# A chain of four spectral blocks and an MLP: other orders of work at the ends and beginnings of the stages

## Chip, cores and metric

The kernel runs on one core of a Trainium2 chip. The metric is device time in microseconds (us) from start to end of one execution. All arithmetic is fp32.

## What is computed

The reference passes an image batch x of shape (2, 64, 64, 384) through four residual blocks of the same kind. In each, the channels are split in 8 blocks of 48:

```python
xf = rfft2(x)                              # over the 64 x 64 pixels
h  = act(xf @ w1 + b1)                     # complex, one 48 x 48 matrix per channel block
y  = shrink(h @ w2 + b2)                   # complex; softshrink in layers 0, 2 and 3
x  = irfft2(y) + x
```

Layers 0, 2 and 3 have ReLU and softshrink. Layer 1 has GELU, keeps only 32 of the 64 row frequencies, takes its input through a LayerNorm over the 384 channels, and is followed by a second LayerNorm and an MLP with 1536 hidden units on each of the 8192 pixels:

```python
h = afno2d(layer_norm(x)) + x
m = gelu(layer_norm(h) @ mlp_w1 + b1) @ mlp_w2 + b2 + h
```

## The kernel before

A *block* g (0 to 31) is one layer's 48 channels: g = 0 to 7 is layer 0, 8 to 15 layer 1, 16 to 31 layers 2 and 3. Two blocks share a residual buffer `xs` (three buffers, filled and stored by SyncE's DMA queue). Each block goes through six steps on PE, each with its PSUM bank, and each emptied by another engine:

- f1 (L504) transforms along the columns, from `xn`, a ring of 6 chunks of 8 channels x 64 rows, turned so that channels come first; a call takes two chunks, a block three calls. In layers 0, 2 and 3 GpSimd turns the chunks (`turn`, L1170). The result is scaled into `z` (ScalarE L729; in the first block of a stage half of it by VectorE, L915).
- f2 (L523) transforms along the rows, emptied into `zf` by ScalarE (L749); m1 (L537) is the first complex matrix, emptied into `h` by ScalarE (L772); m2 (L555, in layer 1 L565) the second. Per block these go in 9 groups t (4 in layer 1). m2 is emptied by VectorE: a clamp (L928) and four subtractions into `u` (L934), which is the softshrink; in layer 1 copies (L939).
- f5 (L586), six calls per block, is the inverse along one axis, emptied into `v` by ScalarE (L792). It needs the whole of `u`. f6 (L602), eight calls of 8 image rows, is the inverse along the other; VectorE adds it to `xs` (L959, `f6`).

There is no scheduler. Each engine's program writes its order out by hand in a function `spectral(first, last)`, which is called once for each of the three *segments* (stages) g = 0 to 7, 8 to 15 and 16 to 31; the MLP stands between the second and the third. Inside a segment block g + 1's f1 and block g - 1's f5, and block g - 2's f6, are interleaved with block g's groups. At the end of a segment nothing of a next block is left to interleave: what is left is the last f6 of block g - 1, the last m2, and the f5 and f6 of the last block. Calls of one kind that reuse a PSUM bank wait until it is emptied; `drains` and `row_bank` say which f6 calls alternate between two banks.

**From layer 0 to 1.** The LayerNorm needs mean and variance of every pixel over all 384 channels. VectorE takes them from `xs` with BN_STATS (L971), one instruction per image row, after each added residual of an odd block (96 channels) and, for the last two blocks 6 and 7, after each alone (48 channels); it then merges the five entries of a row with BN_AGGR (L976), which reads 30 numbers. GpSimd (`root`, L1186 to L1191) makes the reciprocal root (`pow`, L1189) and a shift per 8 rows, and ScalarE (`normalise_row`, L738) normalises the 64 rows of layer 1's first block, one instruction each, before PE's first f1 of that layer. The other blocks of layer 1 are normalised by VectorE (`centre`, L991 and L993).

**From layer 1 to the MLP.** VectorE takes the statistics of the first 512 pixels (L1052, L1056) after the third of the last block's eight f6 sums and normalises them (L1062) after the eighth. PE transposes (L660), ScalarE scales and shifts (L857), and VectorE splits each of three pieces into a high and a low part (`split_input`, L1069 and L1071), after which the first products of the MLP (L675) start. GpSimd adds the second bias to the skip input `xm` (`root2`, L1202), behind the normalisation alone; every later tile of 512 pixels is prepared the same way while the one before it is multiplied.

**From the MLP to layer 2 (and at the program's start).** ScalarE copies the last rows of the result into `xs` (L898), GpSimd turns six chunks, PE runs three f1 calls. The first and the third f1 call share a bank pair (`LEAD_BANKS`), and the second waits until ScalarE has emptied the first.

## Time and profile before

| | us |
|---|---|
| three runs | 2076.89, 2077.69 (median), 2084.58 |
| the profiled execution, its own time | 2080.81 |
| its span, first to last record | 2079.0 |
| PE busy in the span | 1934.2 (93%), granted clock 0.976 |
| VectorE (DVE) / ScalarE (ACT) / GpSimd (POOL) busy | 1175.1 / 1011.0 / 434.7 |
| MLP, first product to last sum | 643.9 to 1468.0 |

PE is TensorE, whose busy time counts overlapping matmuls; SPq is SyncE's DMA queue. In the chain of waits each piece is what the next one waited for. The first segment ends at about 362, the second at about 643, the third with the program; these four points, with the program's start, are where the change acts.

### The profile page before, as it was taken

Reading aid. Unit: us, or ns where it says so; the run is one execution under the profiler, and the core shown is the slowest. Engines: PE = TensorE matmul, PEld = TensorE weight load, DVE = VectorE, ACT = ScalarE, POOL = GpSimd, SP = SyncE. Lnnn points to the kernel's source line nnn. Section 1 sums busy time; section 2 is a strip of 40 time slices with the busy share of each in tenths; the row PEclk is TensorE's granted clock in tenths of the full one; section 3 lists DMA queues with packets and bytes.
Section 4 is the critical chain, followed back from the end, with each engine's and each line's share of the span. In section 5 each row is a group of like instructions: output and inputs, shape, how many; then the busy total and the mean of one; then the engine's idle time right before and its main releaser. Section 6 shows DMA issues by size and latency. Waiting matters only on the chain.

```text
span 2079.0 us, 68971 instructions
## 1 busy us (share of the span) xinstructions
PE 1934.2 (93%) x31104; PEld 1581.3 (76%) x31104; DVE 1175.1 (57%) x2480; ACT 1011.0 (49%) x1644; POOL 434.7 (21%) x425
## 2 busy tenths in 40 slices
PE   5999995698998999999999999999899999999997
PEld 4777672576776999999999999999677777777774
DVE  3687887987855433333333333332467667666675
ACT  3766545576753333333333333333466556655652
POOL 3212103975721000000000000000321121211200
PEclk9999996799998999999999999999999999999998
DMA  9424728307444111111111111114813555457214
GB/s 169 92 49 84 128 58 140 59 8 125 117 103 98 31 31 31 31 30 30 30 30 30 30 30 30 30 31 73 130 16 68 91 101 103 70 86 127 60 36 95
DMA packets 299701, 141.05 MB, mean 68 GB/s; under 512 B 275760, under 2 KB 298032, under 8 KB 299440
## 3 DMA queue, kind: packets, MB, share of 16 engines
q1 hardware_dynamic: 299440, 137.08, 35.9%
q8 instruction: 224, 3.67, 0.8%
q14 instruction: 37, 0.30, 0.0%
HBM read 74.14 MB, written 62.91 MB: 66 GB/s over the span
## 4 chain that ended last, share of the span: by engine, by line
PE 81%; DVE 9%; ACT 3%; issue 2%; POOL 2%; DMA 2%; SPq 1%; DVEq 0%; POOLq 0%; ACTq 0%
PE ps L690 19%; PE ps L675 19%; PE ps L523 9%; PE ps L586 8%; PE ps L537 8%; PE ps L602 7%; PE ps L555 5%; PE ps L504 4%; DVE u L934 3%; DVE st L971 2%; PE ps L565 1%; DVE xs L959 1%; PE ps L660 1%; ACT zf L749 1%; POOL xs L1180 1%
## 5 line engine op out<-in xcount | busy, mean ns | idle before, releaser
L1083 DVE TENSOR_TENSOR gl<-g,gh 128x512 fp32r<-128x512 f32 x192 | 156.8, 817 | 476.4 <-ACT gh L869 476.4
L934 DVE TENSOR_TENSOR u<-ps,clamp 64x192 f32<-64x192 f32 (+1 forms) x864 | 377.0, 436 | 27.7
L866 ACT ACTIVATE g<-ps,colp 128x512 f32<-128x512 f32 x192 | 132.3, 689 | 529.4 <-PE ps L675 529.4
L523 PEld LDWEIGHTS ps<-const,z 128*48 128x48 f32 x8384 | 266.6, 124 | 117.2 <-issue 107.2
L729 ACT ACTIVATE z<-ps 64x512 f32<-64x512 f32 x366 | 234.6, 641 | 113.4 <-PE ps L504 106.6
L523 PE MATMUL ps<-const,z 128*48 128x64 f32 (+1 forms) x8384 | 271.5, 217 | 14.0 <-issue 9.0
L1170 POOL COPY xn<-xs 128x512 f32<-128x512 f32 x144 | 151.2, 1088 | 552.7 <-PE ps L504 364.3
L690 PE MATMUL ps<-w2h,gh 128*128 128x384 f32 x768 | 261.8, 341 | 0.0
L690 PE MATMUL ps<-w2h,gl 128*128 128x384 f32 x768 | 258.5, 337 | 0.0
L690 PE MATMUL ps<-w2l,gh 128*128 128x384 f32 x768 | 257.5, 335 | 0.0
L537 PE MATMUL ps<-zf,w 112*64 112x512 f32 (+2 forms) x992 | 248.3, 574 | 5.9 <-ACT zf L749 1.3
L602 PE MATMUL ps<-v,const 128*64 128x384 f32 x1024 | 219.0, 507 | 21.8 <-DVE xs L959 19.4
L928 DVE TENSOR_SCALAR clamp<-ps 128x384 f32<-128x384 f32 (+1 forms) x216 | 112.6, 521 | 219.3 <-PE ps L555 218.6
L586 PE MATMUL ps<-const,u 128*64 128x64 f32 x6144 | 219.4, 225 | 13.5 <-DVE u L939 6.4
L675 PE MATMUL ps<-mth,w1h 128*128 128x512 f32 x576 | 225.0, 391 | 4.0 <-DVE mtl L1071 4.0
L675 PE MATMUL ps<-mth,w1l 128*128 128x512 f32 x576 | 228.1, 396 | 0.0
L675 PE MATMUL ps<-mtl,w1h 128*128 128x512 f32 x576 | 227.8, 396 | 0.0
L772 ACT ACTIVATE h<-ps,w 113x512 f32<-113x512 f32 (+1 forms) x248 | 162.7, 656 | 122.5 <-PE ps L537 120.1
L586 PEld LDWEIGHTS ps<-const,u 128*64 128x64 f32 x6144 | 199.8, 139 | 29.1 <-ACT v L792 7.5
L749 ACT ACTIVATE zf<-ps 112x512 f32<-112x512 f32 (+1 forms) x216 | 121.3, 561 | 145.1 <-PE ps L523 144.7
L555 PE MATMUL ps<-w,h 113*64 113x96 f32 x3168 | 173.8, 248 | 10.5 <-issue 6.2
L602 PEld LDWEIGHTS ps<-v,const 128*64 128x64 f32 x1024 | 71.2, 139 | 142.8 <-issue 74.1
(70 smaller groups left out, 2516.2 us busy)
## 6 DMA issues: line engine op xcount, KB each, us to landing
after<-xs SPq DMA_DIRECT2D x96, 384.0 KB, 5.4
xs<-after SPq DMA_DIRECT2D x94, 384.0 KB, 8.9
after<-om SPq DMA_DIRECT2D x32, 384.0 KB, 4.3
out<-xs SPq DMA_DIRECT2D x32, 384.0 KB, 5.4
xm<-after SPq DMA_DIRECT2D x30, 384.0 KB, 6.3
xs<-in_x SPq DMA_DIRECT2D x24, 384.0 KB, 8.4
wstage<-in_spectral SPq DMA_DIRECT2D x16, 210.0 KB, 5.7
xs<-in_x SPq DMA_DIRECT2D x4, 768.0 KB, 11.9
```

The costliest lines, as they stand in the source:

```text
L523: mm = pe.matmul(ps[a * SIDE:a * SIDE + BLOCK, F2_BANK, n * L.kh:(n + 1) * L.kh], z[:, g % 2, slot, :], basis(col + a * SIDE, L.kh), start ...
L537: mm = pe.matmul(ps[rows, M1_BANK, 0:width], w[unit % 2][0:MIX, g % 2, rows], zf[0:MIX, n % 2, 0:width], start=True, stop=True)
L555: mm = pe.matmul(ps[b * SIDE:(b + 1) * SIDE, bank, p * PAIR:(p + 1) * PAIR], h[0:ROWS, n % 2, c * SIDE:(c + 1) * SIDE], mix[0:ROWS, g % 2, ...
L586: mm = pe.matmul(ps[a * SIDE:(a + 1) * SIDE, bank, c * SIDE:(c + 1) * SIDE], u[:, g % 2, k * CHAN + c, BATCH * a:BATCH * a + SPAN], basis( ...
L602: mm = pe.matmul(ps[a * SIDE:(a + 1) * SIDE, F6_BANKS[row_bank(g, k)], 0:ROWCHUNK * BLOCK], basis(C_D6 + a * SIDE, SIDE), v[:, g % 2, rows ...
L675: mm = pe.matmul(ps[:, MM1_BANKS[n % 2], :], a[:, at], b[r][:, k, :], start=k == 0 and m == 0, stop=k == KC - 1 and m == 2)
L690: mm = pe.matmul(ps[:, MM2_BANKS[j], 0:CHANNELS], a[:, n % 4, part], b[:, at], start=n == 0 and m == 0, stop=n == HC - 1 and m == 2)
L729: act.activation(to, data, ACT.Copy, scale=layer_of(g).forward).then_inc(z_ready, 1)
L772: act.activation(h[0:ROWS, n % 2, 0:width], ps[0:ROWS, M1_BANK, 0:width], L.act, bias=w[g // 2 % 2][0:ROWS, g % 2, READY_BIAS:W_ALL]).then ...
L934: dve.tensor_tensor(u[to, g % 2, :, start + b:start + size:BATCH], whole, limited, ALU.subtract).then_inc(u_ready, 1)
L1083: dve.tensor_tensor(gl[:, n % 4, :], g[:, n % 2, :], gh[:, n % 4, :], ALU.subtract).then_inc(g_low, 1)
L1170: pool.tensor_copy(xn[:, n % RING], channels(g, k)).then_inc(xt_ready, 1)
```

## The change

1. At the end of segments 1 and 3 VectorE empties the last two m2 groups around one f6 sum, instead of behind one and then three; PE runs one f6, m2, one f6 and then f5 and f6 in turns.
2. The statistics of block 6 are no longer taken after each of its f6 sums but in one batch of 64 BN_STATS behind the last of them. GpSimd (`merge`, 13 instructions on the freed ring `xn`) merges the six half entries of blocks 0 to 5 into one, so that BN_AGGR reads 15 numbers.
3. The last 16 of the 64 rows of block 8 are normalised by VectorE (`last_rows`: one subtraction, two multiplications); ScalarE does 48.
4. At the end of layer 1 the f6 of block 13 go three to a group and leave two groups earlier, three of block 14's go inside the last group, on two banks in turns. VectorE normalises the first MLP tile after the sixth of the last f6 sums, and GpSimd's skip addition also waits until the tile's low parts are there, in every tile.
5. At the program's start and before layer 2 the six chunks are turned by VectorE (0, 2), ScalarE (1, 3) and GpSimd (4, 5); the three first f1 calls of a segment have three bank pairs and wait for no emptying.

```diff
+def ends(g):
+    return any(g == last - 1 for _, last in SEGMENTS)
+
 def drains(g, k):
 
-    last = [b for _, b in SEGMENTS if g < b][0]
-    return g == last - 1 or g == last - 2 and k >= layer_of(g).first_rows
+    if ends(g) or ends(g + 1) and k >= layer_of(g).first_rows:
+        return True
+    return ends(g + 2) and layer_of(g).norm
...
 def row_bank(g, k):
-    return 1 if drains(g, k) and k % 2 else 0
+
+    if not drains(g, k):
+        return 0
+    return 2 - k % 2 if layer_of(g).norm else k % 2
...
+    if layer_of(g).norm and ends(g):
+        return [[(g - 2, k) for k in (0, 1, 2)], [(g - 2, k) for k in (3, 4, 5)], [(g - 2, k) for k in (6, 7)],
+                [(g - 1, k) for k in (0, 1, 2)]][t]
...
+def inverse_at(g, t):
+
+    order = [1, 1, 1, 2, 2, 2] if layer_of(g).norm and ends(g) else layer_of(g).f5_at
+    return at_slot(order, t)
...
-        F1_BANKS, M2_BANKS, F6_BANKS = (0, 1), (4, 7), (6, 0)
+        F1_BANKS, M2_BANKS, F6_BANKS = (0, 1), (4, 7), (6, 0, 1)
         F2_BANK, M1_BANK, F5_BANK = 2, 3, 5
         LAST_BANKS = (F5_BANK, M1_BANK)
-        LEAD_BANKS = (F1_BANKS, (6, 7), F1_BANKS)
+        LEAD_BANKS = (F1_BANKS, (6, 7), (4, 5))
...
+        BEFORE = 2 * (PAIRS - 1)
+        ACT_ROWS = SIDE - 2 * ROWCHUNK
...
                 if L.norm and g == BLOCKS:
-                    pe.wait_ge(rows_ready, SIDE)
+                    pe.wait_ge(rows_ready, ACT_ROWS)
+                    pe.wait_ge(rows_last, 2)
                 elif L.norm:
                     pe.wait_ge(xn_ready, chunk - CHUNKS * (BLOCKS + 1) + 1)
+                elif not leads(g):
+                    pe.wait_ge(xt_ready, turned_before(g) + 2 * k + 2)
+                elif k < 2:
+                    done = 2 if g else 0
+                    pe.wait_ge(xt_dve, done + k + 1)
+                    pe.wait_ge(xt_act, done + k + 1)
                 else:
-                    pe.wait_ge(xt_ready, chunk + 1 - (CHUNKS * BLOCKS if L.index > 1 else 0))
-
-                free = z_before(g, k - 1 if leads(g) and k == TWINS - 1 else k)
-                shared = z_shared_before(g, k - 1 if k == TWINS - 1 else 0)
+                    pe.wait_ge(xt_ready, turned_before(g) + 2)
+
+                free = z_before(g, 0 if leads(g) else k)
+                shared = z_shared_before(g)
...
+                    if g == 2 * BLOCKS:
+                        pe.wait_ge(gap_clear, 2)
...
-                        behind = at_slot(L.f5_at, t) if g > first else []
+                        behind = inverse_at(g, t) if g > first else []
+                        if L.norm and ends(g):
+                            f2(g, t)
+                            for n in range(3):
+                                for k in behind[n:n + 1]:
+                                    f5(g - 1, k)
+                                for r in rows[n:n + 1]:
+                                    f6(*r)
+                            m2(*((g, t - 1) if t else (g - 1, L.n - 1)))
+                            continue
...
-                m1(g, layer_of(g).n - 1)
-                for k in range(L.first_rows, 4):
+                m1(g, L.n - 1)
+                rows = range(3, ROWCHUNKS) if L.norm else range(L.first_rows, ROWCHUNKS)
+                for k in rows[0:1]:
                     f6(g - 1, k)
-                m2(g, layer_of(g).n - 1)
-                f6(g - 1, 4)
+                m2(g, L.n - 1)
+                for k in rows[1:2]:
+                    f6(g - 1, k)
                 for k in range(CHUNKS):
-                    if k < 3:
-                        f6(g - 1, 5 + k)
                     f5(g, k, LAST_BANKS[k % 2], 2)
+                    for r in rows[k + 2:k + 3]:
+                        f6(g - 1, r)
                 for k in range(ROWCHUNKS):
                     f6(g, k)
 
...
+            def turn_first(g, k):
+
...
+                act.activation(xn[:, (CHUNKS * g + k) % RING], channels(g, k), ACT.Copy).then_inc(xt_act, 1)
 
...
-                    for r in range(SIDE):
+                    for r in range(ACT_ROWS):
                         normalise_row(r)
+                else:
+                    for k in (1, 3):
+                        turn_first(first, k)
...
-                if L.index == 0 and (g % 2 or last):
...
+                if L.index == 0 and g % 2:
+
+                    row_statistics(g, k)
+                    if ends(g):
+
+                        if k == 0:
+                            dve.wait_ge(merged, MERGES)
                         dve.wait_ge(st_done, (STATS - 1) * SIDE + (k + 1) * ROWCHUNK)
                         for r in range(k * ROWCHUNK, (k + 1) * ROWCHUNK):
-                            dve.bn_aggr(mv[:, r, :], st[:, r].rearrange("p a b -> p (a b)")).then_inc(mv_ready, 1)
...
+            def row_statistics(g, k):
+
...
+                for r in range(k * ROWCHUNK, (k + 1) * ROWCHUNK):
+                    data = xs[buffer_of(g // 2)][:, r, :]
+                    if single:
+                        data = data[:, g % 2 * BLOCK:(g % 2 + 1) * BLOCK]
+                    dve.bn_stats(st[:, r, g - PAIRS + 1 if single else g // 2, :], data).then_inc(st_done, 1)
...
+            def last_rows():
+
+                dve.wait_ge(mv_ready, SIDE)
...
+                def part(first, last):
+                    return (xn[:, :, :, first:last].rearrange("p k c r -> p (k c) r"), [P, BLOCK, last - first])
+
+                to, size = part(ACT_ROWS, SIDE)
+                dve.tensor_tensor(to, xs[buffer_of(PAIRS)][:, ACT_ROWS:, 0:BLOCK].rearrange("p r c -> p c r"),
+                                  mv[:, ACT_ROWS:, 0].unsqueeze(1).to_broadcast(size), ALU.subtract).then_inc(centred_last, 1)
+                dve.wait_ge(centred_last, 1)
+                for n, r in enumerate(range(ACT_ROWS, SIDE, ROWCHUNK)):
+                    dve.wait_ge(root_last, n + 1)
+                    to, size = part(r, r + ROWCHUNK)
+                    dve.tensor_tensor(to, to, rstd[:, r:r + ROWCHUNK].unsqueeze(1).to_broadcast(size),
+                                      ALU.mult).then_inc(rows_last, 1)
...
+                if not norm:
+                    for k in (0, 2):
+                        turn_first(first, k)
+                if LAYER[first // BLOCKS].index == 2:
+                    dve.memset(ps[HALF:SIDE, F2_BANK, :], 0.0).then_inc(gap_clear, 1)
...
+                        late = ends(g) and L.full and t == L.n - 1
+                        if late:
+                            m2(g, t - 1)
...
-                for k in range(L.first_rows, 4):
+                rows = range(3, ROWCHUNKS) if norm else range(L.first_rows, ROWCHUNKS)
+                if norm:
+                    f6(g - 1, rows[0])
+                m2(g, L.n - 1)
+                for k in rows[1 if norm else 0:]:
                     f6(g - 1, k)
-                m2(g, layer_of(g).n - 1)
-                for k in range(4, ROWCHUNKS):
-                    f6(g - 1, k)
+                if L.index == 0:
+                    for k in range(ROWCHUNKS):
+                        row_statistics(g - 1, k)
                 for k in range(ROWCHUNKS):
                     f6(g, k)
                     if norm and k == 2:
                         dve.wait_ge(head_copied, 1)
                         statistics(0, 0)
-                if norm:
-                    normalise(0, 0)
+                    if norm and k == 5:
+                        normalise(0, 0)
+                if L.index == 0:
+                    last_rows()
...
-                if k == 0:
+                if k == (CHUNKS - 2 if leads(g) else 0):
...
+                late = k - ACT_ROWS // ROWCHUNK
+                if late >= 0:
+                    pool.wait_ge(rs_step, 3 + 3 * (k - late) + late)
+                    pool.tensor_tensor(rstd[:, at], rstd[:, at], power[:, :].to_broadcast([P, ROWCHUNK]),
+                                       ALU.pow).then_inc(root_last, 1)
+                    return
...
+            def merge():
+
+                pool.wait_ge(st_done, (PAIRS - 1) * SIDE)
+                pool.wait_ge(f1_done, TWINS * BLOCKS)
...
+                    pool.wait_ge(mt_low, KC * (r + 1) + i * (2 * KC))
                     pool.tensor_tensor(xm[:, r], xm[:, r], b2row[:, :].unsqueeze(1).to_broadcast([P, 4, CHANNELS]),
                                        ALU.add).then_inc(skip_ready, 1)
...
-                        else:
+                        elif not leads(g) or k >= CHUNKS - 2:
                             turn(g, k)
...
+            merge()
```

The order of the instructions on VectorE at the end of layer 0, before. `clamp` and `u` are m2 being emptied, `xs<-ps,xs` is an f6 sum, `x8` is the eight rows of one f6 chunk; the first two rows are group 6 of block 7:

```order
L928 TENSOR_SCALAR clamp<-ps 128x384
L934 TENSOR_TENSOR u<-ps,clamp 64x48x4 x4
L959 TENSOR_TENSOR xs<-ps,xs 128x8x48
L971 BN_STATS st<-xs 128x6 x8
L928 TENSOR_SCALAR clamp<-ps 128x288
L934 TENSOR_TENSOR u<-ps,clamp 64x48x3 x4
```

and now, from the same group on:

```order
L986 TENSOR_SCALAR clamp<-ps 128x384
L992 TENSOR_TENSOR u<-ps,clamp 64x48x4 x4
L986 TENSOR_SCALAR clamp<-ps 128x288
L992 TENSOR_TENSOR u<-ps,clamp 64x48x3 x4
L1017 TENSOR_TENSOR xs<-ps,xs 128x8x48
L986 TENSOR_SCALAR clamp<-ps 128x288
L992 TENSOR_TENSOR u<-ps,clamp 64x48x3 x4
L1017 TENSOR_TENSOR xs<-ps,xs 128x8x48 x7
L1040 BN_STATS st<-xs 128x6 x64
```

Before, the group of 288 columns (the eighth) stands behind an f6 sum and its statistics, and the ninth behind three more such pairs; now one sum stands between the two, and the seven others and all 64 statistics follow.

PE at the same place, before (`ps<-w,h` is the ninth m2, `ps<-v,const` f6 at x2 a call, `ps<-const,u` f5 at x16 a call):

```order
L602 MATMUL ps<-v,const 64x384 x6
L555 MATMUL ps<-w,h 64x96 x6
L602 MATMUL ps<-v,const 64x384 x4
L586 MATMUL ps<-const,u 64x64 x16
L602 MATMUL ps<-v,const 64x384 x2
L586 MATMUL ps<-const,u 64x64 x16
L602 MATMUL ps<-v,const 64x384 x2
L586 MATMUL ps<-const,u 64x64 x64
L602 MATMUL ps<-v,const 64x384 x16
```

and now the part up to the second f5:

```order
L637 MATMUL ps<-v,const 64x384 x2
L590 MATMUL ps<-w,h 64x96 x6
L637 MATMUL ps<-v,const 64x384 x2
L621 MATMUL ps<-const,u 64x64 x16
L637 MATMUL ps<-v,const 64x384 x2
L621 MATMUL ps<-const,u 64x64 x16
```

The pair of one f6 and one f5 goes on until the sixth f5: five f6 calls stand between the six f5 calls where two did.

VectorE from layer 1 to the MLP, now (`stat`, `counts` and `mv` are the first tile's statistics, `xh` its normalisation, `mth` and `mtl` its split):

```order
L1160 BN_STATS stat<-xm 128x6 x4
L1162 COPY counts<-stat 128x4
L1164 BN_AGGR mv<-stat 128x2 x4
L1017 TENSOR_TENSOR xs<-ps,xs 128x8x48 x3
L1170 TENSOR_SCALAR xh<-xm,mv,rstd 128x384 x4
L1017 TENSOR_TENSOR xs<-ps,xs 128x8x48 x2
L1177 CAST mth<-mt 128x512
```

Before, all five sums stood ahead of the normalisation.

## Rows read from the trace of the kernel before

**Rows 1.** Part 4 of the page, the chain that ended last: shares by engine
```profile
PE 81%; DVE 9%; ACT 3%; issue 2%; POOL 2%; DMA 2%; SPq 1%; DVEq 0%; POOLq 0%; ACTq 0%
```

**Rows 2.** The chain of waits, layer 0 to 1: start us, us, what
```profile
324.28 1.98 PE ps L586 x32
...
334.82 0.57 DVE xs L959
...
357.88 1.66 POOL rstd L1189
...
359.86 2.70 ACT xn L738 x8
...
362.60 2.03 PE ps L504 x64
```

**Rows 3.** Timeline of DVE, end of layer 0: start us, us, line, operation
```profile
316.02 0.44 DVE L928 TENSOR_SCALAR clamp<-ps 128x288 f32<-128x288 f32 x1
...
322.35 0.44 DVE L928 TENSOR_SCALAR clamp<-ps 128x288 f32<-128x288 f32 x1
...
335.41 0.98 DVE L971 BATCH_NORM_STATS2 st<-xs 128x6 f32<-128x48 f32 x8
```

**Rows 4.** The chain of waits, end of layer 3
```profile
2052.35 1.15 PE ps L586 x32
2053.50 0.65 PE ps L602 x4
...
2055.73 3.75 PE ps L586 x128
```

**Rows 5.** A window: us, PE busy (instructions), granted clock, DMA share, GB/s
```profile
326.00:328.00 2.00, 2.00 (x26) 0.55 1.32 183
```

**Rows 6.** BN_AGGR by its two lines: count, duration ns min/median/max, start times, shape
```profile
L976 DVE BATCH_NORM_AGGREGATE mv<-st x64: 231/232/292, 336.4 to 357.1; 128x2 f32<-128x30 f32 x64
...
L1056 DVE BATCH_NORM_AGGREGATE mv<-stat x64: 148/151/176, 630.3 to 1380.5; 128x2 f32<-128x6 f32 x64
```

**Rows 7.** The timeline of ACT, the 64 rows of layer 1's first block
```profile
340.41 22.14 ACT L738 ACTIVATE xn<-xs,shift,rstd 128x48 f32<-128x48 f32 x64 [6.55 <-POOL shift L1191]
```

**Rows 8.** The timeline of DVE in an MLP tile
```profile
670.67 2.46 DVE L1083 TENSOR_TENSOR gl<-g,gh 128x512 fp32r<-128x512 f32 x1 [1.47 <-ACT gh L869]
...
689.39 0.69 DVE L1071 TENSOR_TENSOR mtl<-mt,mth 128x512 fp32r<-128x512 f32 x1
...
692.89 0.69 DVE L1083 TENSOR_TENSOR gl<-g,gh 128x512 fp32r<-128x512 f32 x1 [2.33 <-ACT gh L869]
```

**Rows 9.** The timeline, MLP to layer 2
```profile
1468.66 12.07 POOL L1170 COPY xn<-xs 128x512 f32<-128x512 f32 x12 [76.73 <-ACT xs L898]
...
1470.77 1.63 PE L504 MATMUL ps<-const,xn 64*64 64x64 f32 x64 [3.38 <-issue]
...
1473.82 3.69 PE L504 MATMUL ps<-const,xn 64*64 64x64 f32 x128 [1.42 <-POOL xn L1170]
```

**Rows 10.** Window of layer 1's end: us, PE, PEld, DVE, ACT, POOL, clock
```profile
612.00:616.00 4.00, 3.41 (x47) 1.77 (x44) 3.29 (x7) 0.92 (x2) 0.00 (x0) 1.00 0.93 197
```

**Rows 11.** The timeline, layer 1 to the MLP
```profile
632.42 0.56 DVE L959 TENSOR_TENSOR xs<-ps,xs 128x384 f32<-128x384 f32 x1 [0.83 <-PE ps L602]
...
635.46 1.64 DVE L1062 TENSOR_SCALAR xh<-xm,mv,rstd 128x384 f32<-128x384 f32 x4
...
637.24 3.43 POOL L1202 TENSOR_TENSOR xm<-xm,b2row 128x1536 f32<-128x1536 f32 x1 [5.16 <-DVE xh L1062]
...
638.72 2.24 DVE L1069 CAST mth<-mt 128x512 fp32r<-128x512 f32 x1 [1.62 <-ACT mt L857]
...
641.60 0.42 DVE L1069 CAST mth<-mt 128x512 fp32r<-128x512 f32 x1
```

**Rows 12.** The chain of waits in the same tile
```profile
691.46 6.26 PE ps L690 x36
```

**Rows 13.** The chain of waits at the program's start
```profile
13.86 13.90 DMA xs<-in_x
```

76 lines of the change are left out of this document (58 added, 18 removed).

## The prediction

> **What bounds the kernel now.** I read the shares of the chain of waits first. The chain that ended last runs through PE for 81% of the span, DVE for 9%, ACT for 3% and POOL for 2% [rows 1]: PE is the bound nearly everywhere, and what this change can win lies in the few places where PE stands still. Then the chain in order of time shows these places. From layer 0 to layer 1 the first f5 of block 7 starts at 324.28, the first f6 sum of block 7 at 334.82, the root for the last eight rows at 357.88, the last eight rows on ACT at 359.86, and the first f1 of layer 1 at 362.60 [rows 2]: PE has little to do for 25 us. The other three places are the start of the MLP, the start of layer 2 and the two ends of the program. Inside the stages and in the MLP the change moves nothing that PE waits for, but for one new wait on POOL (below).
>
> The profiled execution took 2080.8 us (span 2079.0); the median of the three runs is 2077.7, 3.1 lower. Gains are worked out against the profile and taken off the median.
>
> **Layer 0 to 1.** Now DVE empties the eighth m2 group at 316.02, behind an f6 sum (0.57) and eight BN_STATS (0.98), and the ninth at 322.35, behind three more such pairs [rows 2, 3]; f5 follows at 324.28. A group takes 1.9 (322.35 to 324.25). In the new order the eighth starts at about 314.5, one sum stands between, and the ninth ends at 314.5 + 1.9 + 0.6 + 1.9 = 318.9. So f5 starts 5.4 earlier. But five f6 calls now stand between the six f5 calls where two did. An f6 costs PE 0.65 at full clock, as at the end of layer 3, and an f5 0.94 (3.75 for four) [rows 4]. Before, the six f5 and two f6 end at 333.2 (334.82 less the first f6, 0.9, and the emptying of the last f5, 0.7), 8.9 after the start; part of that ran at the lower clock of 1.2 GHz, after a pause of PE: in the window of 326 to 328 the granted clock was still 0.55 [rows 5]. Three more f6 add 1.95: the last f5 ends at 318.9 + 8.9 + 1.95 = 329.8, the last f6 of block 6 one f5 sooner, its sum at 329.4. Behind it stands the batch of 64 BN_STATS, 8 x 0.98 = 7.85. **So the first f6 sum of block 7 starts at 337.3, 2.5 later than now.** The statistics that stood in PE's shadow stand behind it.
>
> Per chunk of eight rows DVE now takes 2.8 (334.82 to the end of the last BN_AGGR, 357.3, in eight steps [rows 2, 6]). BN_AGGR takes 232 ns on 30 numbers and 151 on 6 [rows 6], 3.4 ns a number; 15 fewer save 51 ns, 0.41 a chunk. Eight chunks of 2.39 end at 356.4. POOL's short root for the last chunk, without shift, takes 2.0 with its addition (`pow` alone 1.66 [rows 2]): 358.4. DVE's subtraction for 16 rows (768 elements) lies beside it, and one multiplication (384 elements, some 0.5 by the f6 sum of the same size, 0.57) ends at 359.0. ACT's 48 rows start 2.1 later than the 340.41 of now (2.5 less the 0.4 of the first chunk), and at 2.70 per eight rows [rows 2, 7] end at 358.7: the two branches are level. f1 starts at 359.0 instead of 362.6, a gain of 3.5. I take 0.3 off for DVE and POOL in each other's way: a DVE subtraction that takes 0.69 alone took 2.46 beside POOL's addition [rows 8]. **3.2.** Its ends: if PE stays at the lower clock for the whole interleaving, f5 and f6 cost about double and the batch starts some 2 later, and if DVE's subtraction is held for one `pow` another 1.6 goes: -0.4. If the clock never falls, 4.4. GpSimd's merge (13 instructions of up to 384 elements) starts when the statistics of block 5 are there, ahead of 316.02 [rows 3], and is wanted at 339: by the turning copies of 512 elements, 1.0 each [rows 9], it takes less than 13, hidden. Without that cover it would cost at most those 13. What is late next is POOL's share in layer 1's first block, which starts with the end of the first f1 and so moves with it.
>
> **Layer 1 to the MLP.** PE is nearly full until the last f6 calls: it is busy for 3.41 of the 4.00 from 612 to 616 [rows 10], so the new interleaving has about 0.6 of idle time to win; I take **0.4** (a new wait for the two banks in turns, at the first group, could cost 1: -1 to 0.7). Next the normalisation: it starts at 635.46, after the eighth sum; the sixth starts at 632.42 and ends at 632.98 [rows 11]. So DVE could start 2.5 earlier, but PE's transposes stand behind its eighth f6, which ends where the eighth sum starts, 0.5 ahead of 635.46. They start at 635.0 instead of 637.15: **2.2** (1.6 to 2.6). The two sums left fit in the 1.5 until ACT delivers the first piece. Last, the first CAST: 2.24 beside POOL's addition of 3.43, and 0.42 alone [rows 11]. The addition now waits for the low parts: **1.8** (1.5 to 1.9).
>
> The same wait acts in all 15 later tiles. There the low part of the third piece is done at 690.1, and the addition (3.5) ends at 693.6. The next `gl` wants to run at 692.89 [rows 8] and is held to about 694.2. PE needs it for the last of three batches of 2.09 that begin at 691.46, so at 695.64 [rows 12]: 1.4 to spare, cost 0.
>
> **MLP to layer 2.** POOL's copies take 1.0 each, the first f1 starts at 1470.77 after two and ends at 1472.4, and the other two run from 1473.82 to 1477.5 [rows 9]. Now DVE and ACT make the first two chunks at once. No row shows this copy on DVE. Its nearest bound is the CAST of as many elements, 0.42 alone and held to POOL's end beside it [rows 11]; so between 0.5 and 2.4 after 1468.66. I take the value behind one copy of POOL's: f1 at 1470.1, since POOL issues two single copies and not one long addition. Then the three f1 run back to back, 1.63 + 2 x 1.97 = 5.6, and end at 1475.7: **1.8**. With 0.5, the end is at 1475.0 (2.5); with 2.4, at 1476.8 (0.7).
>
> The Trainium skill's page "VectorE: DVE Perf Modes" (section "What auto-detection actually checks") says that a single-source operation with both sides in SBUF takes a mode with two ports, and "GPSIMD Engine Reference" (section "Specifications") that GpSimd's SBUF interfaces contend with just such instructions. By that rule the new DVE copies would stand in the way of POOL's, and this term would be its lower end, 0.7. The held CAST in this trace agrees with it.
>
> **The program's two ends.** At the start PE's first three f1 end earlier, but the next one needs data whose transfer lands at 27.76 (13.86 + 13.90) [rows 13], whatever the engines do: **0**. At the end of layer 3 the ninth m2 is emptied two f6 sums and a gap of PE sooner, 2.0, and the three added f6 take 1.95 back, with some waits saved: **0.3** (0 to 0.6). The stores behind the last sum are the same.
>
> **Sum.** 3.2 + 0.4 + 2.2 + 1.8 + 1.8 + 0.3 = 9.7. The profile's 2080.8 becomes 2071.1, the median 2077.7 becomes **2068.0**. The lower ends together give 2.4, the upper 12.7.
>
> **The rivals.** What a measurement of this kernel can tell from no change is about 0.5%, 10.4 us; my forecast lies just inside it.
>
> *The batch of statistics eats the gain* (chance 0.22): PE stays at 1.2 GHz through the interleaving, since it still pauses ahead of the ninth group. For it speaks that the clock was back only in the window of 326 to 328, 2 to 4 after the first f5 [rows 2, 5]; against it that f5 starts sooner after the pause. The first term is 1.2 instead of 3.2: 2070.0.
>
> *POOL holds the DVE copies* (0.08): they run only behind both of POOL's, as the CAST ran only behind the addition [rows 11]. Against it: two short copies leave a gap between them. The term before layer 2 is 0.7 instead of 1.8: 2069.1. It is the rule of the two pages cited above.
>
> *More than counted* (0.26): the clock is back at once, the copies are free, PE's idle time in layer 1's last block goes: 4.4 + 0.7 + 2.4 + 1.9 + 2.5 + 0.5 = 12.4, 2065.3.
>
> *The skip addition holds the MLP* (0.04): the spare 1.4 us in each tile is used up, for example since the addition is itself stretched by DVE's work, so that `gl` ends after 695.64 and PE waits in each of 15 tiles. Each 0.1 beyond costs 1.5; behind an addition that starts at 692.8 `gl` would end at 696.9, 1.25 late, 19 in all: 2087, slower. It decides from an overrun of 0.65 on. Against it: the longest held `gl` was 2.46.
>
> *The start counts after all* (0.03): if the transfer lands earlier, up to 2.5 more, 2065.5. Against it: the queue begins before the engines do.
>
> My own case has the remaining 0.37, 2066.5 to 2069.5.
>
> **Numbers.** Range 2063 to 2075.5: from the upper ends with 2 for the spread of the runs to the lower ends; it leaves out the rival on the other side and the tails. Faster by over 0.5% means under 2067.3: all of *more than counted* and of the early start, and a third of my own case, 0.41. Slower 0.04. Within 0.5%: 0.55.
>
> **What would show it.** Right: f5 of block 7 at about 319; the 64 BN_STATS in one block from 329.5 to 337.3; BN_AGGR at 180 ns; the first f1 of layer 1 near 359; the first CAST at 0.42 and the first MLP product 4 earlier relative to the end of f5; first f1 of layer 2 some 1.4 behind ACT's copy; no pause of PE in the MLP. Wrong: a first f1 of layer 1 at 361 or later, a pause before the last batch of a tile, or layer 1's last block longer than now.

## The result, and the profile after

The changed kernel takes 2073.95 us (median of 20 runs, 2068.14 to 2085.54), the kernel before 2080.5 in 20 runs beside it: 0.9970 of it, with a 95% interval of 0.9958 to 0.9981. That is 6.2 us less (4.0 to 8.7), where 9.7 were forecast. The gain is real and smaller than the sum of the terms; 9.7 less is a ratio of 0.9953, just outside the interval. The forecast time, 2068.0, lies 5.9 below the measured one. Of that 2.8 are no fault of the terms: they were taken off the median of three runs, 2077.7, where 20 runs have 2080.5.

The profiled execution took 2071.34 us, with a span of 2069.6. Four places answer to rows of before. The first is the timeline of the changed kernel from layer 0 to layer 1 (start us, us, engine, line, operation, idle before and what ended it):

```profile
319.78 0.45 DVE L986 TENSOR_SCALAR clamp<-ps 128x288 f32<-128x288 f32 x1
...
321.72 1.50 PE L621 MATMUL ps<-const,u 128*64 128x64 f32 x32 [0.94 <-DVE u L992]
...
331.55 0.56 DVE L1017 TENSOR_TENSOR xs<-ps,xs 128x384 f32<-128x384 f32 x1 [1.08 <-PE ps L637]
332.02 7.13 DVE L1040 BATCH_NORM_STATS2 st<-xs 128x6 f32<-128x48 f32 x64
...
339.07 0.54 DVE L1017 TENSOR_TENSOR xs<-ps,xs 128x384 f32<-128x384 f32 x1
...
340.72 0.79 DVE L1028 BATCH_NORM_AGGREGATE mv<-st 128x2 f32<-128x15 f32 x8
...
341.60 0.20 POOL L1292 TENSOR_TENSOR rstd<-mv,eps 128x8 f32<-128x8 f32 x1 [8.80 <-DVE mv L1028]
...
343.99 0.20 POOL L1292 TENSOR_TENSOR rstd<-mv,eps 128x8 f32<-128x8 f32 x1
...
357.30 1.51 DVE L1062 TENSOR_TENSOR xn<-xs,mv 128x768 f32<-128x768 f32 x1
357.82 0.99 POOL L1292 TENSOR_TENSOR rstd<-mv,eps 128x8 f32<-128x8 f32 x1
...
360.93 0.78 DVE L1068 TENSOR_TENSOR xn<-xn,rstd 128x384 f32<-128x384 f32 x1 [1.53 <-POOL rstd L1296]
...
361.81 5.22 PE L537 MATMUL ps<-const,xn 64*64 64x64 f32 x192 [9.29 <-issue]
```

What to see: the ninth m2 group is emptied at 319.78 instead of 322.35 [rows 3], then DVE does nothing but short sums until 331.55 and 7.13 us of statistics in one block after it. DVE's step for eight rows has fallen to 2.25, but POOL's root now starts every 2.39 (341.60, 343.99): POOL has become the slower of the two. Its last addition takes 0.99 instead of 0.20 beside DVE's subtraction.

The second place is the timeline from layer 1 to the MLP, against [rows 11]:

```profile
631.26 1.64 DVE L1170 TENSOR_SCALAR xh<-xm,mv,rstd 128x384 f32<-128x384 f32 x4
...
634.52 0.43 DVE L1177 CAST mth<-mt 128x512 fp32r<-128x512 f32 x1 [0.69 <-ACT mt L915]
...
637.85 0.50 PE L721 MATMUL ps<-mth,w1h 128*128 128x512 f32 x1 [2.66 <-DVE mtl L1179]
637.88 3.75 POOL L1349 TENSOR_TENSOR xm<-xm,b2row 128x1536 f32<-128x1536 f32 x1 [7.11 <-DVE mtl L1179]
```

The CAST takes 0.43, and POOL's addition stands behind the low parts. The first product took 0.50; before, it took 0.79 (at 643.86). Windows of both kernels show the granted clock beside it (the third number from the end, as a share of 2.4 GHz), first before, then after:

```profile
640.00:642.00 2.00, 0.00 (x0) 0.00 (x0) 1.97 (x3) 2.00 (x5) 0.67 (x1) 0.50 0.87 218
644.00:646.00 2.00, 2.00 (x5) 1.61 (x6) 0.27 (x1) 0.00 (x0) 0.00 (x0) 0.50 1.25 289
```
```profile
635.50:637.50 2.00, 0.00 (x0) 0.00 (x0) 1.93 (x5) 2.00 (x5) 0.00 (x0) 1.00 0.05 11
637.50:639.50 2.00, 1.65 (x7) 1.37 (x8) 0.77 (x2) 0.99 (x3) 1.62 (x1) 1.00 0.37 53
```

Before, PE came out of its pause at 1.2 GHz (0.50), after a pause of 4.0; in the change it comes out at 2.4, after one of 2.7. That is one profile of each. In three of the ten variants of the changed kernel below, a_start, a_l2 and a_hold, the first product takes 0.79 or 0.80 behind the same pause, as here in a_start:

```profile
635.92 0.80 PE L725 MATMUL ps<-mth,w1h 128*128 128x512 f32 x1 [2.66 <-DVE mtl L1183]
```

The third place is the start of layer 2, against [rows 9]:

```profile
1459.83 0.52 ACT L956 ACTIVATE xs<-om 128x384 f32<-128x384 f32 x1 [5.50 <-DVE om L1199]
1460.44 2.08 ACT L784 ACTIVATE xn<-xs 128x512 f32<-128x512 f32 x2
1460.44 2.01 DVE L1050 COPY xn<-xs 128x512 f32<-128x512 f32 x2 [0.64 <-ACT xs L956]
...
1461.61 4.33 PE L537 MATMUL ps<-const,xn 64*64 64x64 f32 x173 [2.41 <-DVE xn L1050]
...
1466.67 30.89 SPq L383 DMA_DIRECT2D xs<-after  x16
...
1467.04 0.56 PE L537 MATMUL ps<-const,xn 64*64 64x64 f32 x19 [1.10 <-issue]
...
1469.16 1.52 PE L558 MATMUL ps<-const,z 128*48 128x64 f32 x24 [1.56 <-ACT z L774]
...
1476.83 1.12 PE L558 MATMUL ps<-const,z 128*48 128x64 f32 x17 [2.97 <-issue]
```

The first f2 starts 9.33 behind ACT's copy; before it was 11.11 (1468.02 to 1479.13). So the 1.8 of the forecast is there. But then PE stands for 2.97 us in the middle of the next f2 groups and waits for nothing the profile shows; at the same instruction it stood for 0.27 before. From the MLP's last xh to layer 2's first m2 clamp 100.49 us pass where 97.90 passed before.

The pause is not all of that loss. The windows from the first f2 to the pause, and from the pause to the clamp, first before, then after:

```profile
1479.13:1482.34 3.21, 3.21 (x107) 2.54 (x108) 0.00 (x0) 1.64 (x3) 1.60 (x2) 1.00 1.30 185
```
```profile
1469.16:1473.86 4.70, 4.70 (x107) 3.92 (x108) 0.00 (x0) 1.67 (x3) 0.58 (x1) 0.64 1.31 197
1476.83:1478.95 2.12, 2.12 (x31) 2.07 (x32) 0.00 (x0) 0.94 (x2) 0.00 (x0) 0.50 1.32 185
```

The same 107 matmuls take 4.70 instead of 3.21, since the granted clock is at 1.2 GHz for most of them (0.64 on average, 1.00 before). So 1.5 of the 1.8 is gone when the pause begins; the pause costs 2.7 more than before, and PE comes out of it at 1.2 GHz again (0.50).

The fourth place, the end of layer 3, gains nothing: the last clamp comes 1.93 earlier relative to the rest, and 17.18 instead of 15.25 pass from it to the last sum. From the fourth clamp from the end to the last sum 25.46 pass in both kernels (2040.19 to 2065.65, and 2030.53 to 2055.99).

### The profile page after: what moved, and what is told of

The parts are those of the page before. It is cut to its first block, busy times and chain, and to the rows that moved or that the text cites. A ratio compares the mean times of both kernels' runs of the same rounds, so it can differ in the third digit from the quotient of the medians.

```text
span 2069.6 us, 68991 instructions
## 1 busy us (share of the span) xinstructions
PE 1928.7 (93%) x31104; PEld 1577.5 (76%) x31104; DVE 1158.6 (56%) x2487; ACT 1009.1 (49%) x1632; POOL 438.4 (21%) x426
## 3 DMA queue, kind: packets, MB, share of 16 engines
q8 instruction: 224, 3.67, 0.8%
## 4 chain that ended last, share of the span: by engine, by line
PE 78%; DVE 8%; ACT 4%; SPq 4%; issue 2%; DMA 2%; POOL 1%; DVEq 0%; ACTq 0%
PE ps L736 19%; PE ps L721 19%; PE ps L558 8%; PE ps L621 8%; PE ps L572 7%; PE ps L637 6%; PE ps L590 4%; PE ps L537 4%; DVE u L992 3%; SPq L383 2%; DVE st L1040 2%; DVE xs L1017 1%; PE ps L706 1%; PE ps L600 1%; DMA wraw<-in_w 1%
## 5 line engine op out<-in xcount | busy, mean ns | idle before, releaser
L1191 DVE TENSOR_TENSOR gl<-g,gh 128x512 fp32r<-128x512 f32 x192 | 142.8, 744 | 498.3 <-ACT gh L927 498.3
L1276 POOL COPY xn<-xs 128x512 f32<-128x512 f32 x136 | 145.1, 1103 | 537.8 <-PE ps L537 361.8
L537 PE MATMUL ps<-const,xn 64*64 64x64 f32 x6144 | 122.1, 233 | 58.6 <-issue 23.0
```

The costliest lines, as they stand in the source:

```text
L537: mm = pe.matmul(ps[j * SIDE:(j + 1) * SIDE, banks[b], c * SPAN:(c + 1) * SPAN], xn[rows, slot, first + j, :], const[rows, C_D1:C_D1 + SPA ...
L1276: pool.tensor_copy(xn[:, n % RING], channels(g, k)).then_inc(xt_ready, 1)
```

## The experiments

Every run leaves a profile besides its times. One time of 12 runs is known to about 3 us; a stretch between two landmarks of one profile is known better, so both are read. Behind each name stands its ratio to the kernel before, with the 95% interval (2080 to 2082 us, measured beside each). "Tail" is the start of ACT's copy ahead of layer 2 (1459.83 above).

**a_start**: the first six turning copies on POOL again, at the program's start alone.

```diff
+def spread(g):
+    return leads(g) and g != 0 and not layer_of(g).norm
...
-                if k == (CHUNKS - 2 if leads(g) else 0):
+                if k == (CHUNKS - 2 if spread(g) else 0):
...
-                        elif not leads(g) or k >= CHUNKS - 2:
+                        elif not spread(g) or k >= CHUNKS - 2:
```

> The changed kernel with the program's first six turning copies all on POOL again, as before; layer 2's stay shared. In the profile of the change the first m2 clamp stood 1.5 us later than before (36.84 against 35.31) and the middle of layer 0 2.8 later. Theory S (the shared turns start the first blocks in a way that makes the next transfers and PE's pauses longer): the first clamp is back at 35.3, the clamp of 191 is back at 191.1, and the time is 2 to 3 below the change's 2074.0. Rival (the 2.8 is what single executions differ by, and the prediction's 0 for the start was right): the clamps scatter and the time is within 1 of 2074.0.

Measured: 0.9968 (0.9953 to 0.9983), 2074.1, as the change. First clamp at 37.47, clamp of the middle of layer 0 at 193.13. Theory S falls. The kernels below whose start is the change's have their first clamp between 35.40 and 37.77, and **b_mlp**, whose start is that of before, has it at 36.70, not 35.31: most of the 1.5, and about half of the 2.8, was one execution against another.

**a_l2**: the same for layer 2 alone.

> The changed kernel with layer 2's first six turning copies all on POOL again; the program's first stay shared. The clear of the second f2 bank stays ahead of the first f1. Theory L (the 1.8 won up to the first f2 of layer 2 is given back, because PE then pauses for 1.1 and 3.0 us with no wait to be seen while the 16 loads run): the first f2 stands 1.8 later behind the ACT copy, but by the middle of the first block the distance is the change's again, and the time stays within 1 of 2074.0. Rival (the pause of 3.0 was chance, the 1.8 is real): 1.5 to 2.5 slower, 2076.

Measured: 0.9955 (0.9938 to 0.9972), 2071.7, not slower. The first f2 stands 9.55 behind the tail, nearly as in the change (9.33), where Theory L had it 1.8 later. So the copies on three engines bring only 0.2 of the 1.8. a_old2 below also takes the third bank pair back and has its first f2 at 9.53, and a_old3 also the wait of the second f1 and has it at 11.07: the rest of the gain comes from the second f1 being free of ACT. The copies do start the first f1 1 us sooner (1.78 behind the tail, not 2.73), but PE then stands for 1.10 in the third f1 (ahead of 1467.04). The pause in f2 is 4.51 instead of 2.97, and the first m2 clamp stands 100.75 behind the last xh. Theory L holds in that the local gain doesn't survive; the time came out lower than its 2074, by more than the 1 us that it gave, with intervals that overlap.

**a_mix**: the statistics of block 6 in DVE's gaps.

```diff
+                behind = {2: (0, 1), 3: (2,), 4: (3,), 5: (4,), 6: (5,), 7: (6, 7)} if L.index == 0 else {}
                 for k in rows[1 if norm else 0:]:
                     f6(g - 1, k)
-                if L.index == 0:
-                    for k in range(ROWCHUNKS):
-                        row_statistics(g - 1, k)
+                    for n in behind.get(k, ()):
+                        row_statistics(g - 1, n)
```

> The changed kernel with the 64 BN_STATS of block 6 not in one batch of 7.1 us behind its last sum, but in DVE's gaps between the sums of rows 2 to 7 of block 6 (1.0 to 1.8 us each while PE does f5 and f6), all behind the ninth m2 group as in the change. Theory B (the batch stands on the path, and DVE has room for nearly all of it): the first sum of block 7 at 334.0 instead of 339.07, the first f1 of layer 1 at 356.8 instead of 361.8, the time 5 below the change's, 2069. Rival 1 (the statistics hold the sums, the sums hold f6 and with it f5): PE's interleaving ends 2 to 3 later and the gain is 2 to 3. Rival 2 (POOL's root at 2.39 per eight rows and ACT's 48 rows set the end): gain about the same 5, since both start with the first BN_AGGR; if instead they are bound to something earlier, under 2.

Measured: 0.9936 (0.9919 to 0.9953), 2069.2. Its timeline of DVE:

```profile
328.03 0.56 DVE L1017 TENSOR_TENSOR xs<-ps,xs 128x384 f32<-128x384 f32 x1
328.50 0.97 DVE L1040 BATCH_NORM_STATS2 st<-xs 128x6 f32<-128x48 f32 x8
329.61 0.56 DVE L1017 TENSOR_TENSOR xs<-ps,xs 128x384 f32<-128x384 f32 x1
...
331.66 1.85 DVE L1040 BATCH_NORM_STATS2 st<-xs 128x6 f32<-128x48 f32 x16
333.68 0.56 DVE L1017 TENSOR_TENSOR xs<-ps,xs 128x384 f32<-128x384 f32 x1 [0.17 <-PE ps L637]
```

The sums keep PE's pitch of 1.58 (328.03, 329.61), as without statistics between them; the first sum of block 7 stands at 333.68, the first f1 of layer 1 at 356.44 (forecast 334.0 and 356.8). From the 41st m2 clamp to that f1 4.7 less pass than in the change. Theory B holds: the batch stood on the path. Rival 1 doesn't show, since the sums aren't held. Rival 2 forecast the same gain and isn't told apart: from the first sum of block 7 to the first f1 22.76 pass here and 22.74 in the change, so the same thing sets the pace there.

**b_mlp**: the MLP's part alone, in the kernel before (with it the f6 banks of the change in `row_bank` and `F6_BANKS`, which the diff here doesn't show).

```diff
+                    pool.wait_ge(mt_low, KC * (r + 1) + i * (2 * KC))
-                if norm:
+                    if norm and k == 5:
                         normalise(0, 0)
```

> The kernel before with the MLP's part of the change alone: POOL's skip addition waits for the low parts, the first normalisation stands behind the sixth sum instead of the eighth, and the last row banks lie in 0 and 1 as the change has them, which the early turns need. Prediction's terms: 2.2 + 1.8 = 4.0, so 2080.5 becomes 2076.5. Theory C (the shorter pause of PE also keeps its clock up: in the change the first products of the MLP ran at 0.50 and 0.40 us where they took 0.79 and 0.63): 2.1 more, 6.1 in all, 2074.4, and the MLP's middle 6.1 earlier relative to the last f5 of layer 1.

Measured: 0.9977 (0.9962 to 0.9991), 2075.1, a gain of 4.8 by the ratio, with an interval that holds both 4.0 and 6.1. From the first xh to the first product 6.59 pass instead of 8.40, the CAST's 1.8 exactly. The first product took 0.50 at the full clock; from there to the second tile's xh 22.61 passed, where before had 23.24 and the change 21.05. So the clock gave 0.6 here, not Theory C's 2.1. Over all profiles that stretch is 21.0 to 23.6, and it is 21.0 in just those five of the changed kernels in which the granted clock stays at 2.4 GHz: the clock gives back up to 2.2, not in every execution.

**a_old2**, **a_old3** and **b_free** ask why PE pauses in layer 2. a_old2 has the old copies and banks there; a_old3 also the old wait of the second f1; b_free is the kernel before without that one wait. The diff shows a_old3 (in a_old2 the first line has `g and k == 2` for `g and k`), and then b_free.

```diff
-                free = z_before(g, 0 if leads(g) else k)
+                free = z_before(g, (1 if g and k else 0) if leads(g) else k)
-        LEAD_BANKS = (F1_BANKS, (6, 7), (4, 5))
+            return F1_BANKS if g and k == 2 else LEAD_BANKS[k]
```
```diff
-                free = z_before(g, k - 1 if leads(g) and k == TWINS - 1 else k)
+                free = z_before(g, (k - 1 if k else 0) if leads(g) and g else k - 1 if leads(g) and k == TWINS - 1 else k)
```

> The changed kernel with the whole start of layer 2 as before: the six copies on POOL, the third f1 in the first bank pair again and behind its reader. Theory K (PE's code for the middle of block 16's first f2 groups arrives about 17 us after ACT's last copy once the 16 loads run, and PE, which is now there sooner, stands for 2.8 to 4.5; slower starts find it there): from the MLP's last xh to the first m2 clamp of layer 2 98 to 99 us as before and in the MLP's part alone (97.9, 98.9), where the change and its three variants have 100.3 to 100.8; the time 2 below the change's 2074.0. Rival (the pause is a thing of the new program's layout, not of when PE gets there): 100 or more, the time as the change's or 1.8 slower.

> As a_old2, and the second f1 of layer 2 also waits for ACT's reading of the first f1 again, as the kernel before had it (there the second f1 stands 1.1 us behind the fourth copy for that). Now nothing of PE's order at layer 2's start differs from before. Theory K2 (a code packet that PE asks for about 8.0 us behind ACT's last copy, just as the loads' first data run, comes only at 14.3; one asked for 1 us later, behind that burst, at 11.7): the second packet 11.5 to 12 us behind ACT's last copy, no pause over 0.5 in the first f2 groups, last xh to first m2 clamp 98 to 99, the time 2 below the change's. Rival (it is the new program's layout in memory): packet at 14 again and 100.5 or more.

> The kernel before with one wait less: the second f1 of layer 2 no longer waits for ACT's reading of the first one (it uses another bank pair). PE is some 1 us sooner at the point where it asks for the next packet of code. Theory K2: the packet lands at about 14.3 behind ACT's last copy instead of 11.7, PE stands for 3 to 4.5 us in the first f2 groups, last xh to first m2 clamp is 100.5 instead of 97.9 and 98.9, and the kernel gets 2 slower for a wait less (2082.5 against 2080.5). Rival (layout): the packet stays at 11.7, and the clamp comes up to 1 us sooner.

**a_hold**: SP holds the loads.

```diff
             token_mlp_moves()
+            sp.wait_ge(f2_done, groups_before(2 * BLOCKS) + 1)
             load_unit(2 * PAIRS + 1)
```

> The changed kernel with SP holding the 16 loads at layer 2's start until the first f2 of block 16 is done, 4 us later than in the change. Theory K: the packet of PE's code that lands in 1473 to 1474 of the change's profile (the first loads being under way since 1468) is no longer behind the loads and comes 2 to 5 earlier, the pause of 2.97 in the first f2 groups is under 0.5, and the first m2 clamp stands 97.5 to 98 after the last xh instead of 100.5. The loads land 4 later, and POOL's copies of block 18 then wait longer, so the time is between 1 slower and 2 faster than the change. Rival (the pause has nothing to do with the loads): the pause stays at about 3 and the time gets 1 to 3 slower.

The DMA view shows what was sought. Besides the data's queue (q1) there is q8, "instruction": 224 packets of 0.02 MB in the whole span. The view of the changed kernel over 1473.75 to 1474.00, a quarter of a microsecond (queue: packets, MB, share of 16 engines):

```profile
q1 hardware_dynamic: 115, 0.04, 129.6%
q8 instruction: 1, 0.02, 36.7%
```

Three such packets lie in the 17 us from 1464 on, at 1464.50, 1473.75 and 1480.50, and PE goes on at 1467.04 and 1476.83, 2.5 and 3.1 behind the first two. I take them for PE's code. In each kernel the start of the second packet is given by the quarter of a microsecond in which it lies (us; the start of the third f1 is given where a row shows it, in before and a_old3 by the end of the second, 1475.85 and 1469.70):

```
kernel      ratio    third f1  second packet  pause in   last xh to    
                     - tail    - tail         f2         first clamp
before      -        7.8       11.73          0.27        97.90
b_mlp       0.9977   -         11.59          none        98.92
a_old3      0.9970   7.8       12.14          0.92        97.86
the change  0.9970   -         13.92          2.97       100.49
a_start     0.9968   -         14.09          3.30       100.81
a_mix       0.9936   -         13.80          2.75       100.28
a_nomerge   0.9992   -         13.69          2.91       100.47
a_rows      0.9994   -         14.33          3.27       100.82
a_l2        0.9955   6.8       14.26          4.51       100.75
a_old2      0.9966   6.8       14.28          4.59       100.81
b_free      0.9996   6.8       15.10          4.18       101.91
a_hold      0.9958   -         10.66          none        97.88
a_mixhold   0.9931   -         11.04          none        98.14
a_mixhold1  0.9949   -         13.32          2.28        99.74
```

Here is the timeline of b_free and then that of a_old3:

```profile
1472.16 3.67 PE L504 MATMUL ps<-const,xn 64*64 64x64 f32 x128 [3.39 <-issue]
...
1476.17 1.24 PE L504 MATMUL ps<-const,xn 64*64 64x64 f32 x64 [0.33 <-POOL xn L1170]
...
1487.81 1.12 PE L523 MATMUL ps<-const,z 128*48 128x64 f32 x17 [4.18 <-issue]
```
```profile
1464.57 1.67 PE L545 MATMUL ps<-const,xn 64*64 64x64 f32 x64 [3.34 <-POOL xn L1285]
...
1467.66 3.69 PE L545 MATMUL ps<-const,xn 64*64 64x64 f32 x128 [1.42 <-POOL xn L1285]
```

Theory K, that the packet comes at the same time and PE merely stands there earlier, fell with a_old2: a start only 1 us slower than the changed one kept the late packet and a pause of 4.59. K2 holds from both sides for the packet. In the changed program, PE's order of before brings the packet back to 12.14 and the clamp to 97.86 (a_old3); in the program before, taking one wait away moves the packet from 11.73 to 15.10 and costs 4.0 up to the clamp (b_free). So it isn't the program's layout. And with the loads held the packet comes at 10.66 (a_hold): it is the loads that it stands behind. What isn't shown is why 1 us of PE's lead moves it by 2 to 3. PE passes the matmul ahead of which it stood in the third f1 (the 174th) 7.2 to 7.5 us behind the tail in all kernels with a late packet, and at 8.3 to 8.7 in before, b_mlp and a_old3. From there to the packet 6.2 to 7.9 pass in the late ones and 3.1 to 3.7 in those three and in the two that hold the loads longest. The loads' data peak at about 300 GB/s near 8 us behind the tail, in the change near 9. So the early packets aren't those asked for behind that peak: their point lies in it.

The clock is a second loss beside the packet, and the runs separate the two. With the loads held the pause in f2 is gone, but the first f2 and f1 run at 1.2 GHz as in the change:

```profile
1467.98:1471.35 3.37, 3.37 (x89) 3.11 (x89) 0.00 (x0) 0.49 (x1) 0.59 (x1) 0.50 0.10 14
```

So a_hold ends at 97.88, the 97.90 of before, and not 1.8 below it. In a_l2 and a_old2 the first f2 and f1 run at full clock (0.88 and 1.16 us, where the change has 1.52 and 1.99), but the packet is late and the pause longer, 4.5: they end at 100.8. No kernel here has both the early packet and the full clock together with the early first f2, so none shows the 1.8.

The Trainium skill's page "Runtime: NRT & Kernel Launch" (section "Instruction fetch mechanics") says that an engine's program comes in blocks of 16 KiB over a DMA queue of its own, and that the cost of passing from one to the next is mostly hidden. The blocks agree with the packets here (224 of 3.67 MB in all). Hidden they are not everywhere: besides the pause above, the pauses of PE with "issue" as their cause, over 0.35 us each and without the waits ahead of the layers' first f1, add up to 25 to 36 us in every profile here. That all of them are packets, and that loads delay each, isn't shown.

What it is worth in the whole time is less clear. a_hold is 2.5 below the change by its ratio, a little more than the forecast's 2 at most, but the two intervals overlap; a_old2 and a_old3 (2076.1) aren't faster, though a forecast of 2 stood for each, and b_free (2080.1) isn't slower than the kernel before (2080.7), though a loss of 2 was forecast. In its profile the 30 m2 groups behind the first 31 take 119.86 where they took 124.07; but a_start and a_l2 have 120.2 and 121.0 there, and the other changed kernels 121.9 to 124.8, so whether a pause moved is a pause saved elsewhere isn't told from what single executions differ by.

**a_nomerge** and **a_rows** size the two other parts between layers 0 and 1 (a diff each; without the merge GpSimd's 13 instructions are gone too).

```diff
-                            dve.bn_aggr(mv[:, r, :], st[:, r].rearrange("p a b -> p (a b)")[:, 3 * (BEFORE - 1):]).then_inc(mv_ready, 1)
+                            dve.bn_aggr(mv[:, r, :], st[:, r].rearrange("p a b -> p (a b)")).then_inc(mv_ready, 1)
```
```diff
-        ACT_ROWS = SIDE - 2 * ROWCHUNK
+        ACT_ROWS = SIDE
```

> The changed kernel without GpSimd's merge; each BN_AGGR takes all 30 numbers. Prediction: 0.41 per eight rows, 3.3 us. But in the change's profile POOL's root takes 2.39 per eight rows and DVE only 2.25, so POOL sets the pace. Theory P: without the merge DVE takes 2.66 and sets it, 0.27 a chunk or 2.0 to 2.4 us more to the first f1 of layer 1. Rival (ACT's rows at 2.57 per eight end last): under 1.

> The changed kernel with all 64 rows normalised by ACT, none by DVE. ACT starts at 344.15 and takes 0.32 a row, so 64 rows end at 364.8, against 361.7 where DVE's last multiplication ends: 3.1 later, first f1 at 364.9. Rival (the last roots, with their shift, and nothing beside them come sooner, since DVE's subtraction no longer stretches POOL's addition from 0.20 to 0.99): ACT's own pace still sets the end, so not under 2.

Measured: a_nomerge 0.9992 (0.9975 to 1.0009) and a_rows 0.9994 (0.9978 to 1.0010), each 4.5 to 5 slower than the change. From the 41st clamp to the first f1 of layer 1, a_nomerge takes 172.04 where the change took 167.90: 4.1 longer, more than either theory had. Eight BN_AGGR go from 0.79 to 1.33 us (1.05 were expected), so the step for eight rows is 2.79 instead of POOL's 2.39, 3.2 in eight of them; and the last addition on POOL, beside DVE's subtraction, takes 1.44 instead of 0.99. Theory P is right in who sets the pace and short in the price. a_rows takes 3.7 longer than the change there (3.1 expected).

**a_mixhold** and **a_mixhold1**: both repairs together; the second holds the loads only for the third f1.

```diff
+            sp.wait_ge(f1_done, 2 * BLOCKS * TWINS + TWINS)
```

> The changed kernel with both repairs: BN_STATS of block 6 in DVE's gaps (a_mix, 2069.2) and the 16 loads held until layer 2's first f2 is done (a_hold, 2.5 below the change). If the two are independent: 2066.5 to 2067, a ratio of 0.9925 to the kernel before; last xh to first m2 clamp 97.9. Rival (the later loads cost in block 18 what the packet saves): 2069.

> As a_mixhold, with a shorter hold: the loads wait for the third f1 of layer 2, so they are issued about 1.5 us later than in the change instead of 4.4 us. Theory K2: PE has asked for its packet some 0.7 us ahead of that, and it lands before the data, at 11 or sooner behind ACT's last copy: last xh to first m2 clamp 97.9 as with the long hold, and the loads are 3 sooner: 2066. Rival (the packet needs 3.5 us even on an idle queue, so the burst still catches it): 100 to 101, and 2069.

Measured: 0.9931 (0.9911 to 0.9950), 2067.3, and 0.9949 (0.9932 to 0.9965), 2070.0. The long hold keeps the packet early and is 0.0005 from a_mix, within what the intervals leave; that it adds anything to a_mix isn't shown. The short one misses: the packet comes at 13.32, PE stands for 2.28, about as its rival had it. a_mix and a_mixhold beat both given kernels: by their ratios they are 13 to 14 us below the kernel before and 7 to 8 below the change.

## Why the prediction was off

The stretches between six landmarks, averaged over all profiles whose code there is the same as before's or the change's, show where each term went (us, with the number of profiles):

```
stretch                        before        changed        moved   forecast
start to the 41st m2 clamp     191.60 (3)    192.95 (10)    +1.4     0
to layer 1's first f1          171.72 (3)    167.69 (6)     -4.0    -3.2
to the first xh                273.40 (2)    269.80 (11)    -3.6    -2.6
first to last xh               750.87 (2)    748.16 (11)    -2.7    -1.8
to the 13th clamp of layer 2   139.57 (2)    141.82 (5)     +2.2    -1.8
to the last sum                538.61 (3)    538.47 (11)    -0.1    -0.3
sum                                                         -6.9    -9.7
```

The sum agrees with the 6.2 of the times.

- **Layer 0 to 1, 3.2 forecast, 4.0 measured.** Right in most of its mechanism: f5 5.4 sooner relative to the rest, the batch of 64 on the path, the first sum of block 7 later than before. The batch took 7.13, not 7.85, and BN_AGGR 165 ns, not 180. POOL's pace of 2.39 set the end, not DVE's 2.25; by chance that is the step the forecast had used. The rival of the batch that eats the gain didn't come, but a_mix shows that the batch still costs 4.7 of what the new order could win. My own working had named it ("the statistics that stood in PE's shadow stand behind it") without asking whether DVE had room for them. (362.6 less 359.0 is 3.6, not the 3.5 of the working.)
- **Layer 1's end and the normalisation, 0.4 and 2.2.** From ACT's last copy of layer 1 to the first xh the change and b_mlp save 2.9, of the stretch's 3.6; against b_free, whose code there is that of before, they save only 1.5 (9.46, where before has 10.82), so the 2.2 lies between. The rest, with the 0.4, isn't told apart from the spread of single profiles (267.2 to 274.0).
- **The first CAST, 1.8.** Measured 1.81. Beside it lies up to 2.2 for the clock, in some executions, which I hadn't counted: the term for a shorter pause of PE should have asked at which clock PE comes out.
- **The 15 later tiles, 0.** Right: from the second xh to the last 719.53 pass before and 719.56 after, so the rival of the skip addition didn't come.
- **MLP to layer 2, 1.8: the step that failed, by 4.0.** The sum stopped at the end of the three f1, as if everything behind would follow. PE then runs at 1.2 GHz where it ran at 2.4 (1.5 lost), and arrives at a point in its code whose packet is still behind the loads (2.7 lost); the stretch ends 2.2 later than before. Both the later pause and the clock were put at nothing without a reason. "No pause of PE" was looked for in the MLP, not here. The trace of before had its marks: a pause of 0.27 at the same instruction, and others with "issue" as their cause of 0.4 to 3.1 in the layers.
- **The same term up to the first f2.** The number is right (1.78), and that is partly luck. The forecast had it from DVE and ACT making the first chunks, with the three f1 back to back. The copies alone bring 0.2 (a_l2): the first f1 started 1.2 behind the first copy, not 1.4, but PE stood 1.10 in the third f1. The first of the three packets starts 4.8 to 5.2 us behind the tail in every kernel, and where PE stands for it PE goes on at 7.2 to 7.4, however early it got there (4.7 in a_hold, 6.1 in the change). The rest is the wait of the second f1 that the change dropped. The working also took 1.97 for each of the last two f1, where [rows 9] has 3.69 for both; with 3.69 it would have been 2.1, and its upper end (1469.16 + 5.3) 3.0.
- **POOL holds the DVE copies**, the rival with the rule of the Trainium skill's pages "VectorE: DVE Perf Modes" and "GPSIMD Engine Reference": it came in part. DVE's first copy takes 0.60, its second 1.49, and POOL's first two 1.5 each instead of the 1.0 of [rows 9]:

```profile
1460.96 1.49 DVE L1050 COPY xn<-xs 128x512 f32<-128x512 f32 x1
```
```profile
1460.48 1.48 POOL L1276 COPY xn<-xs 128x512 f32<-128x512 f32 x1 [55.42 <-ACT xs L956]
```

  POOL's first ends at 1461.96, and DVE's second ends half a microsecond behind it: its length is as if it had waited for POOL's first and then run. In that the trace agrees with the rule. But DVE's copies don't wait for both of POOL's, as the rival had it, and the first f1 starts 1.78 behind the start of ACT's copy.
- **The start, 0.** +1.4 on average, with single profiles from 191.6 to 194.5, against 191.1 to 192.0 before. a_start shows that the turning copies aren't the cause. Whether the three bank pairs are, by the same mechanism as in layer 2, wasn't tried; it stays open.
- **The end of layer 3, 0.3.** Measured 0.0: the clamp that comes 1.93 sooner is used up by the added f6, as the 1.95 of the forecast had it. The waits saved were not there.

Three of the stretches came out a little larger than forecast, 2.7 together, the start took 1.4 back and layer 2's start 4.0. The rival *more than counted* had 4.4, 3.1 and 1.9 for those three, where 4.0, 3.6 and 2.7 came; it failed in its 2.5 before layer 2, as my own case did. What the time misses beyond that is the median of three runs, 2.8 too low.

## What to carry to other kernels

Where an engine gets sooner to a place, follow it past the next loads: its code comes by DMA too, and a kernel with 16 loads in flight can take back what an earlier start won. Ask also at which clock it runs there. Holding loads that aren't needed at once for a packet can be tried: here loads held until 11 us behind the tail let the packet come in time, and loads held until 8 us didn't. That either hold shortens the whole isn't shown. And work that is moved off a critical order is better put into the gaps of its engine than in a batch behind it: look for the gaps (here 1.0 us in each 1.58) before deciding that it must stand on the path.

## What the runs showed of the hardware

The packets taken for PE's code have a row of their own in the DMA view (q8, 224 in the span, 0.02 MB). Without loads beside it the second one came 10.7 to 11.0 us behind the tail, with loads 11.6 to 15.1; PE goes on 2.2 to 3.3 us behind the packet's start. Removing one wait of 1.1 us from the kernel before delayed it by 3.4.

PE's granted clock isn't told by the length of a pause alone. At the MLP's start, behind a pause of 4.0 us (3.55 in b_free), the first product took 0.79 (0.75); behind one of 2.7 it took 0.50 to 0.53 in nine profiles and 0.79 or 0.80 in three.

Two copies of DVE beside two of GpSimd, all of 128x512 fp32: 0.60 and 1.49 for DVE's, 1.5 each for GpSimd's, which take 1.0 without them.
